# Layer norms between the stages of an eleven-stage program: part of the rows scaled early, inverse deviations by logarithms, ternary last products taken block by block

**Trace summary.** How to read it: one execution, slowest core, us unless ns; L and a number is a source line. 1 busy time by engine, 2 the same in 40 slices (tenths; PEclk the granted TensorE clock), 3 DMA queues, 4 the chain that set the end, 5 groups by cost and what they waited for, 6 DMA issues and landing times.

```text
span 2634.2 us, 41154 instructions
## 1 busy us (share of the span) xinstructions
PE 2412.4 (92%) x14910; PEld 1127.3 (43%) x14910; DVE 1991.6 (76%) x3085; ACT 1466.9 (56%) x2604; POOL 1197.5 (45%) x980
## 2 busy tenths in 40 slices
PE   6799985998869978996899999999999999999897
PEld 4444434453336764675433333333343334333344
DVE  7798876427878855884588988898889987989632
ACT  5586661627648864884455555455545554555462
POOL 2211110405846631763146666566656565666630
PEclk9799998998989989998899999999999999999999
DMA  5000000100000000000100000000000000000000
GB/s 214 1 1 1 1 0 3 55 4 41 33 17 1 2 33 0 2 1 17 45 1 9 9 9 10 9 6 9 9 10 9 9 6 10 9 10 9 5 1 17
DMA packets 21127, 41.99 MB, mean 16 GB/s; under 512 B 10494, under 2 KB 12670, under 8 KB 19772
## 3 DMA queue, kind: packets, MB, share of 16 engines
q1 hardware_dynamic: 20924, 39.35, 4.3%
HBM read 34.90 MB, written 4.45 MB: 15 GB/s over the span
## 4 chain that ended last, share of the span: by engine, by line
PE 78%; DVE 12%; ACT 4%; issue 3%; POOL 1%; DMA 0%; DVEq 0%; POOLq 0%; ACTq 0%; SPq 0%
PE PS L2695 16%; PE PS L2686 15%; PE PS L1242 6%; PE PS L2658 5%; PE PS L686 2%; PE PS L687 2%; PE PS L688 2%; PE PS L2000 2%; DVE NR L2899 2%; PE PS L1224 2%; PE PS L2020 1%; PE PS L2641 1%; PE PS L2035 1%; PE PS L2016 1%; PE PS L1251 1%
## 5 line engine op out<-in xcount | busy, mean ns | idle before, releaser
L2801 ACT ACTIVATE WK<-PS 128x1024 f32<-128x1024 f32 x512 | 496.8, 1022 | 458.3 <-PE PS L2686 450.8
L2978 POOL TENSOR_TENSOR W<-W,WK 128x512 f32<-128x512 f32 x448 | 575.4, 1286 | 385.5 <-DVE W L2917 385.5
L2899 DVE TENSOR_REDUCE NR<-PS 128x2 f32<-128x1024 f32 x512 | 624.9, 1223 | 132.6 <-PE PS L2659 116.5
L2695 PE MATMUL PS<-WK,W 128*64 128x512 f32 x2048 | 494.1, 603 | 0.0
L2686 PE MATMUL PS<-WK 64*128 64x512 f16 (+1 forms) x4096 | 484.0, 376 | 0.6 <-issue 0.6
L2917 DVE TENSOR_TENSOR W<-W,WK 128x512 f32<-128x512 f32 x448 | 341.0, 763 | 9.9 <-ACT WK L2801 9.6
L2686 PEld LDWEIGHTS PS<-WK 64*128 64x128 f16 (+1 forms) x4096 | 199.0, 94 | 220.0 <-ACT WK L2801 6.5
L2695 PEld LDWEIGHTS PS<-WK,W 128*64 128x64 f32 x2048 | 124.1, 136 | 247.1 <-issue 168.8
L2658 PE MATMUL PS<-WK 64*128 64x512 f16 x512 | 195.4, 382 | 4.9 <-DVE NR L2899 4.4
L2234 POOL TENSOR_TENSOR WK<-WK 128x768 f32<-128x768 f32 (+1 forms) x64 | 147.4, 2322 | 113.1 <-DVE WK L2159 113.1
L2659 PE MATMUL PS<-WK 64*128 64x512 f16 x512 | 195.4, 382 | 0.0
(11 more groups left out here) (370 smaller groups left out, 4275.4 us busy)
## 6 DMA issues: line engine op xcount, KB each, us to landing
XB<-l_rdens SPq DMA_DIRECT2D x62, 128.0 KB, 2.9
W<-in_mw SPq DMA_DIRECT2D x8, 512.0 KB, 11.9
W<-in_l2w SPq DMA_DIRECT2D x1, 3114.0 KB, 11.8
W<-in_f1w SPq DMA_DIRECT2D x1, 2816.0 KB, 18.9
W<-in_l3w SPq DMA_DIRECT2D x1, 2816.0 KB, 9.8
W<-in_f3w SPq DMA_DIRECT2D x1, 2816.0 KB, 10.0
W<-in_mw SPq DMA_DIRECT2D x8, 256.0 KB, 12.1
la_second_tables<-W SPq DMA_DIRECT2D x1, 2048.0 KB, 6.3
```

Of the source, the lines that this page charges most:

```text
L2695: m = e.matmul(k.PS[64 * i:64 * i + 64, 4, :], self.V[:, kt, g, :], self.PTB[kt // 2 % 2][:, kt % 2, i, :], start=kt == 0, stop=kt == NT - 1)
L2801: e.activation(self.PTB[kt // 2 % 2][:, kt % 2, :, :], self.k.PS[:, 2 * (kt % 2):2 * (kt % 2) + 2, :], ACT.Exp, scale=1.0 / 64).then_inc(s ...
L2899: e.tensor_reduce(self.PM[ji % 2][:, u // 4, :, u % 4], self.k.PS[:, bk:bk + 2, :], AX.X, ALU.max).then_inc(self.maxes.sem)
L2978: e.tensor_tensor(ac, ac, p, ALU.add).then_inc(self.acc1.sem)
```

**Old kernel.**

| what | value |
|---|---|
| median of 3 runs | 2634.97 us |
| the profiled execution's own time | 2636.03 us |
| its span in the trace | 2634.2 us |
| mean granted TensorE clock | 0.963 |
| PE busy | 2412.4 us (92%) |
| DVE busy | 1991.6 us (76%) |
| ACT busy | 1466.9 us (56%) |
| POOL busy | 1197.5 us (45%) |
| chain that ended last | PE 78%, DVE 12%, ACT 4%, issue 3%, POOL 1% |

**Computes.**

```python
def _layernorm(x, axis=-1, eps=1e-05):
    m = jnp.mean(x, axis=axis, keepdims=True)
    v = jnp.var(x, axis=axis, keepdims=True)
    return (x - m) / jnp.sqrt(v + eps)
...
    # ternary feed-forward (layers 1 and 3)
    h = jax.nn.silu(_tlin(x, w1_w, w1_s)) * _tlin(x, w2_w, w2_s)
    h = jax.nn.gelu(_tlin(h, h1_w, h1_s), approximate=False)
    h = jax.nn.gelu(_tlin(h, h2_w, h2_s), approximate=False)
    return _tlin(h, w3_w, w3_s)          # (h @ w3_w.T) * w3_s
...
    x = L0_attn_query
    x = _layernorm(x + _L0_attn_ref(x, ...))
    x = _layernorm(x + _L0_ffn_ref(x, ...))     # 8 experts
    x = _layernorm(x + _L1_attn_ref(x, ...))    # decay attention
    x = _layernorm(x + _L1_ffn_ref(x, ...))     # ternary
    x = _layernorm(x + _L2_attn_ref(x, ...))    # selective scan
    x = _layernorm(x + _L2_ffn_ref(x, ...))     # two local attention layers, each with a feed-forward
    x = _layernorm(x + _L3_attn_ref(x, ...))    # 16 heads, 4 key heads
    x = _layernorm(x + _L3_ffn_ref(x, ...))     # ternary
    return x
```

**Modification.** The barrier is split: DVE (and ACT) arrive, work on the norm, and wait after it. The inverse deviations of most norms come from ACT as exp(-0.5 ln v) with one Newton step on DVE behind it; the norm of l0 keeps the old way. In five stages (experts, both ternary ones, the last local feed-forward, l3; `early=3`) the first three blocks are normalized by the old three-step way while the stage is still making the fourth, and only the fourth is left for the next stage. Two norms (behind l1 and behind the scan) take logarithms but no early blocks. In the ternary stages POOL multiplies the last weights by their scales once, DVE's multiplication of each last product is gone, and the last products of blocks 0, 1 and 2 are taken between the products of the second hidden layer. The store of x is two DMAs, twelve tiles and four. `LOGS` is preloaded as ACT's table set at the end of these stages.

```diff
@@ -126,7 +126,13 @@
         self.end = k.counter("stage_end", 4)
 
     def meet(self, e):
+        self.arrive(e)
+        self.wait(e)
+
+    def arrive(self, e):
         e.drain().then_inc(self.end.sem)
+
+    def wait(self, e):
         e.wait_ge(*self.end(4))
 
 
@@ -264,15 +270,20 @@
 def rsqrt(k, e, o, v, n, slot, step, at):
 
 
+    rsqrt_guess(k, e, o, v, n, slot, step, at)
+    for r in range(3):
+        e.wait_ge(*step(at + 2 + 3 * r))
+        rsqrt_step(k, e, o, v, n, slot, step, at + 2 + 3 * r)
+    return at + 11
+
+
+def rsqrt_guess(k, e, o, v, n, slot, step, at):
+
     a = k.NR[:, 0, slot:slot + n]
     e.wait_ge(*step(at))
     e.tensor_single_scalar(a.bitcast(I32), v.bitcast(I32), 1, ALU.logical_shift_right).then_inc(step.sem)
     e.wait_ge(*step(at + 1))
     e.tensor_scalar(o.bitcast(I32), a.bitcast(I32), -1.0, 1597463007.0, ALU.mult, ALU.add).then_inc(step.sem)
-    for r in range(3):
-        e.wait_ge(*step(at + 2 + 3 * r))
-        rsqrt_step(k, e, o, v, n, slot, step, at + 2 + 3 * r)
-    return at + 11
 
 
 def rsqrt_step(k, e, o, v, n, slot, step, at):
@@ -285,17 +296,28 @@
     e.scalar_tensor_tensor(out=o, in0=b, scalar=1.5, in1=o, op0=ALU.add, op1=ALU.mult).then_inc(step.sem)
 
 
+LOGS = "natural_log_exp_and_others"
+
+
 class LayerNorm:
 
 
 
-    STEPS = 13
-
-    def __init__(self, k):
-        self.k = k
+
+
+    FIRST = 13
+
+    def __init__(self, k, early=0, logs=True):
+        self.k, self.early, self.logs = k, early, logs
+        self.steps = 5 if logs else 13
         self.added = k.counter("ln_added", NB)
         self.stats = k.counter("ln_stats", 8 * NB)
-        self.step = k.counter("ln_steps", self.STEPS)
+        if early:
+            self.first = k.counter("ln_first_steps", self.FIRST)
+        self.step = k.counter("ln_steps", self.steps)
+        if logs:
+            self.log = k.counter("ln_logs", 1)
+            self.inv = k.counter("ln_inverses", 1)
...
@@ -323,27 +345,83 @@
         for j in range(n * part, n * part + n):
             e.bn_aggr(k.MV[:, b, j, :], k.ST[:, b, j, :]).then_inc(self.stats.sem)
 
+
+
+    def dve_first(self, e):
+
+        self.dve_first_guess(e)
+        for r in range(3):
+            self.dve_first_step(e, r)
+        self.dve_first_offset(e)
+
+    def dve_first_guess(self, e):
+        k, n = self.k, 4 * self.early
+        var, rs, off = self.scales(0, n)
+        e.wait_ge(*self.stats(8 * self.early))
+        e.tensor_scalar(four4(var), k.MV[:, 0:self.early, :, 1], 1e-5, None, ALU.add).then_inc(self.first.sem)
+        rsqrt_guess(k, e, rs, var, n, 0, self.first, 1)
+
+    def dve_first_step(self, e, r):
+        n = 4 * self.early
+        var, rs, off = self.scales(0, n)
+        e.wait_ge(*self.first(3 + 3 * r))
+        rsqrt_step(self.k, e, rs, var, n, 0, self.first, 3 + 3 * r)
+
+    def dve_first_offset(self, e):
+        var, rs, off = self.scales(0, 4 * self.early)
+        e.wait_ge(*self.first(12))
+        e.scalar_tensor_tensor(out=four4(off), in0=self.k.MV[:, 0:self.early, :, 0], scalar=-1.0, in1=four4(rs), op0=ALU.mult, op1=ALU.mult).then_inc(self.first.sem)
+
+    def dve_scale_first(self, e):
+        e.wait_ge(*self.first(12))
+        self.dve_rows(e, 0, 4 * self.early)
+
+    def act_scale_first(self, e):
+        e.wait_ge(*self.first(self.FIRST))
+        self.act_rows(e, 0, 4 * self.early)
+
+
+
+    def act_logs(self, e):
+        var, rs, off = self.scales(4 * self.early, NT)
+        e.wait_ge(*self.step(1))
+        e.activation(rs, var, ACT.Ln).then_inc(self.log.sem)
+        e.wait_ge(*self.log(1))
+        e.activation(rs, rs, ACT.Exp, scale=-0.5).then_inc(self.inv.sem)
+
     def dve_scale(self, e):
+        k, a = self.k, self.early
+        var, rs, off = self.scales(4 * a, NT)
+        e.wait_ge(*self.stats(8 * NB))
+        e.tensor_scalar(four4(var), k.MV[:, a:, :, 1], 1e-5, None, ALU.add).then_inc(self.step.sem)
+        if self.logs:
+            e.wait_ge(*self.inv(1))
+            rsqrt_step(k, e, rs, var, NT - 4 * a, 4 * a, self.step, 1)
+        else:
+            rsqrt(k, e, rs, var, NT - 4 * a, 4 * a, self.step, 1)
+        e.wait_ge(*self.step(self.steps - 1))
+        e.scalar_tensor_tensor(out=four4(off), in0=k.MV[:, a:, :, 0], scalar=-1.0, in1=four4(rs), op0=ALU.mult, op1=ALU.mult).then_inc(self.step.sem)
+        self.dve_rows(e, 4 * a, NT)
+
+    def act_scale(self, e):
+        e.wait_ge(*self.step(self.steps))
+        self.act_rows(e, 4 * self.early, NT)
+
+    def dve_rows(self, e, a, b):
         k = self.k
-        var, rs, off = self.scales()
-        e.wait_ge(*self.stats(8 * NB))
-        e.tensor_scalar(four4(var), k.MV[:, :, :, 1], 1e-5, None, ALU.add).then_inc(self.step.sem)
-        at = rsqrt(k, e, rs, var, 16, 0, self.step, 1)
-        e.wait_ge(*self.step(at))
-        e.scalar_tensor_tensor(out=four4(off), in0=k.MV[:, :, :, 0], scalar=-1.0, in1=four4(rs), op0=ALU.mult, op1=ALU.mult).then_inc(self.step.sem)
-        for t in range(0, NT, 2):
+        var, rs, off = self.scales(0, NT)
+        for t in range(a, b, 2):
             e.tensor_scalar(k.X[:, t, :], k.X[:, t, :], k.MV[:, t // 4, t % 4, 0:1], rs[:, t:t + 1], ALU.subtract, ALU.mult).then_inc(self.even.sem)
 
-    def act_scale(self, e):
...
-        self.ln = LayerNorm(k)
+        self.ln = LayerNorm(k, early=3)
...
@@ -800,6 +878,8 @@
             n = i + 4 + self.AHEAD
             if n < 32:
                 w_high(n // 4, n % 4)
+        self.ln.act_scale_first(e)
+        e.preload_act_table_set(LOGS)
 
     def act_gates(self, e, b):
         e.wait_ge(*self.gtr(b + 1))
@@ -856,6 +936,13 @@
                 self.dve_gate(e, i // 4 - 2)
             if i > 32 and i % 32 == 7:
                 self.dve_rows(e, i // 32 - 1)
+            if i == 105:
+                self.ln.dve_first_guess(e)
+            elif i in (107, 109, 111):
+                self.ln.dve_first_step(e, (i - 107) // 2)
+            elif i == 113:
+                self.ln.dve_first_offset(e)
+        self.ln.dve_scale_first(e)
         self.dve_rows(e, 3)
 
     def dve_gate(self, e, n):
...
@@ -1040,13 +1127,15 @@
 
     def act(self, e):
         k, c, SC = self.k, self.k.c, self.SC
-        self.begin.meet(e)
+        self.begin.arrive(e)
+        self.before.act_logs(e)
+        self.before.act_scale(e)
+        self.begin.wait(e)
         la = SC[:, 5:6]
         e.wait_ge(*self.dec(2))
         e.activation(SC[:, 2:3], SC[:, 1:2], ACT.Exp).then_inc(self.dexp.sem)
         e.wait_ge(*self.dexp(1))
         e.activation(SC[:, 3:4], SC[:, 2:3], ACT.Ln, bias=c("ones", 0, 1)).then_inc(self.dexp.sem)
-        self.before.act_scale(e)
         self.xt.act(e)
         e.wait_ge(*self.dec(4))
         e.activation(self.DT, c("expn"), ACT.Exp, scale=la).then_inc(self.dexp.sem)
...
@@ -1241,24 +1331,35 @@
                 for j, (p, q) in enumerate(((0, 0), (1, 0), (0, 1))):
                     i = e.matmul(k.bank(2 + (n + 2) % 6), wp[p][:, kb, o], src[q][:, kb, s_], start=kb == 0 and j == 0, stop=kb == 3 and j == 2)
             i.then_inc(self.mid.sem)
-        for b in range(NB):
-            e.wait_ge(*self.gelu(20 + 4 * b))
-            if 27 + b > 20 + 4 * b:
-                e.wait_ge(*self.gelu(27 + b))
-            for j in range(4):
-                t = 4 * b + j
-                for kb in range(4):
-                    i = e.matmul(PS[:, 2 + (b + 4) % 6, j * 128:(j + 1) * 128], self.G2[:, kb, t * 128:(t + 1) * 128], self.w3[:, kb, :], start=kb == 0, stop=kb == 3)
-            i.then_inc(self.last.sem)
+            if n in (21, 25, 29):
+                self.pe_last(e, (n - 21) // 4)
+        self.pe_last(e, 3)
+
+    def pe_last(self, e, b):
+
+        k, PS = self.k, self.k.PS
+        e.wait_ge(*self.gelu(20 + 4 * b))
+        if not b:
+            e.wait_ge(*self.w3s(1))
+        if b >= 2:
+            e.wait_ge(*self.ln.added(b - 1))
+        for j in range(4):
+            t = 4 * b + j
+            for kb in range(4):
+                i = e.matmul(PS[:, self.xbanks[b % 2], j * 128:(j + 1) * 128], self.G2[:, kb, t * 128:(t + 1) * 128], self.w3[:, kb, :], start=kb == 0, stop=kb == 3)
+        i.then_inc(self.last.sem)
 
     def act(self, e):
         k, c, f = self.k, self.k.c, self.f
-        self.begin.meet(e)
+        self.begin.arrive(e)
+        self.before.act_logs(e)
+        self.begin.wait(e)
         e.wait_ge(*self.loaded(16))
         for i in range(4):
             q = slice(i * 256, (i + 1) * 256)
             e.activation(self.WP[0][:, q], self.W[:, q], ACT.Copy).then_inc(self.wh.sem)
-        self.before.act_scale(e)
+            if i == 1:
+                self.before.act_scale(e)
         for b in range(NB):
             s_ = slice(b * 512, (b + 1) * 512)
             e.wait_ge(*self.xtr(b + 1))
@@ -1323,12 +1427,11 @@
             e.wait_ge(*self.high1(n + 1))
```

(79 more changed lines are left out.)

**Effect.** The kernel now needs 0.63% less time.

The changed kernel takes 2617.7 us (median of 4 runs, 2615.3 to 2619.1), the kernel before 2634.8 us in the same comparison: ratio 0.9937, 95% interval 0.9919 to 0.9954. It is faster by 17 us.

The account below looks back on a forecast made before the run. PE was taken to wait between stages for a serial chain on DVE and ACT. Savings at the end and at the stage entries and norms summed to 16.7 us, giving 2618.3 us, range 2611 to 2626.

Parts of the forecast that it names:

- The logarithms: In the norms, Ln and Exp on ACT replace old DVE steps; alone predicted to save 0.8 us.
- new chain: In a norm: one step, two ACT operations with hand-overs (0.65 us), three Newton steps, offset; 1.7 us in place of 2.5.
- The end of the kernel: Last norm and store: 3.2 us by chain, 0.7 by multiplication, 2.5 by smaller store, less 1.1 gelu wait: 5.3 us saved.
- the wait of PE for the last gelu: At the kernel's end PE now waits for the last gelu, a cost of 1.1 us; also counted into the scan.
- Into l3: Entry to l3: 3.2 us go, but early work needs 4.3 us and DVE has 3.04 us free; 1.9 us saved.
- Into f3: Entry to ternary f3: early work taken as hidden in a longer wait for the last products; 2.5 us saved.
- into the scan: Entry to the scan: 2.6 us saved, after the same gelu wait as at the end.
- into l1: Entry to l1: 1.2 us saved, as decay constants stay in the chain and the expert loop carries extra DVE steps.
- Into f1: Entry to ternary f1: 0.5 us saved.
- Local attention: Entry to local attention: 0.9 us saved.
- the inner norms: The two inner norms: 0.9 us saved at each.
- The way to the other side: Ln and Exp get different table sets: two loads in nine norms, 23 us, time about 2641 us; slower given 0.03.

**Why the prediction was right in the sum and where its steps missed.**

The prediction was 2618.3 us, the time 2617.7 us. The main cause of the 17 us is the one it named: the serial chain of DVE and ACT at nine norms, on which PE (at the last norm the store) waits, became shorter, by logarithms on ACT and by scaling twelve of the sixteen tiles before the last addition. With the logarithms alone taken out of the changed kernel it took 2629.1 us, 11.4 us more; with the early blocks alone taken out 2623.5 us, 5.8 us more; with both out 2639.9 us, 22.2 us more and 0.2% slower than the kernel before. The two together are worth more than the whole gain. Beside them the smaller last store is worth 2.8 us (from issue to end 5.5 us with one store, 2.7 us with two) and the multiplication that went 0.7 us in each ternary stage. Yet all that is left when both are out costs about 5 us: 1.0 us of gelu wait in each ternary stage, 1.5 us into l1 and 1.7 us into each ternary stage by the new order of work, and about 3.6 us at a lower clock in l1 and at the opening of the scan, less 1.6 us that the end still wins, 0.6 us into the scan, and what single profiles gain inside other stages.

Point by point:

- **The logarithms were mis-sized.** The prediction took the chain from the first step to the offset to shrink by 0.8 us; with sixteen columns it shrank from 2.51 to 1.34 us, with the four that are left behind early blocks to 1.27 us (the old steps on four columns take 2.37 us). With the old steps put back each norm's boundary was 1.1 to 1.2 us longer, two of them more (1.5 us at the second inner norm, 2.0 us into f3). Two steps of the working failed. It set a new chain that counts the offset as a step (1.7 us) against an old one that ends where the offset starts (2.5 us); like for like it had 1.0 us. And it had given the two operations on ACT with their hand-overs 0.65 us, which take 0.5 us: Ln and Exp start 0.23 us apart, each 0.21 us long, and the hand-overs between the engines are 0.04 and 0.03 us.
- **The end of the kernel: 5.3 us predicted, 6.1 us measured** (7.1 us behind the last product, less the 1.0 us that the wait of PE for the last gelu costs; 1.1 us had been put down for that). The difference is the logarithms again, and the last store, for which 2.5 us had been put down and 2.8 us measured.
- **Into l3: 1.9 us predicted.** The mechanism was there: DVE's thirteen small steps and six rows, 4.1 us, didn't fit into its free time, and the last addition came 1.0 us late (1.3 predicted). Behind it the first copy follows 3.1 us sooner (4.05 in place of 7.14 us), and net 2.1 us are won.
- **Into f3 2.5 us predicted, 3.0 measured; into the scan 2.6 us net of the gelu wait, 2.7 measured; into l1 1.2 predicted, 2.0 at the boundary.** The table loads ahead of l1's decay constants are gone too. For l1 extra DVE steps in the experts' loop had been counted as a cost. No such time can be seen: the loop ended 1.0 us earlier than before, and 1.5 us earlier with the early steps taken out, which is within what profiles of one program differ there.
- **Into f1: 0.5 us of gain predicted, 0.5 us lost.** The step that failed took this boundary as a norm with a shorter chain and left out the new order on ACT: its eight rows (3.2 us) now stand between the two halves of the weights. DVE waits 0.6 us for the second half and then needs 2.0 us for it, beside an operation of POOL, where it needed 1.4 us for both halves before; PE's first products wait for that. This is read from the trace, and no run put the order back alone. Into f3 there are only two rows on ACT, and DVE's four operations take 1.4 us as before. With both gains taken out it costs there too, 1.7 us against the kernel before.
- **Local attention 1.3 us and the inner norms 1.2 and 1.5 us** were predicted at 0.9 each: the logarithms again.
- **What the prediction left out: the clock.** Less the two gelu waits, which it had counted, the boundaries (from the last product of a stage to the first of the next, and the end) won 19.2 us by the trace where 16.7 us were predicted, and 2.0 us were given back inside the stages where nothing was predicted. The products that open the scan took 9.2 us at a mean granted clock of 0.75 where before they took 6.9 us at 1.00, and l1 took 1.8 us longer. The total came within 0.6 us because these two errors, boundaries worth more and stages that gave time back, had opposite signs; that is luck.
- **The way to the other side, Ln and Exp in different table sets (23 us lost),** didn't happen: there is no load between them in any norm. At the end of f3 the set is loaded ahead of time, in 1.28 us directly behind the last gelu, while PE makes the last products. The Trainium skill, "ScalarE: Activation LUTs", section "Table sets: the hidden batching unit", says that one named set holds both exponential and logarithm, so that the pair costs one load; the trace agrees, with 0.23 us from the start of one to the start of the other.

Taking the last products of the ternary stages between the others has no gain of its own: it costs a gelu wait of 1.0 us in each stage. It makes room. With these products together at the end again the last addition came 2.6 us late behind DVE's early work, and the kernel took 2623.5 us.

How much of the time inside the stages is clock, and why the clock falls, stays open. The loss at the opening of the scan and inside l1 came again with a single store (2.4 and 1.8 us), and also with both the logarithms and the early blocks out (2.2 and 1.4 us), so it doesn't need the shorter norms. With the early blocks alone taken out the opening of the scan lost nothing, and that is a good part of why they seem to be worth only 5.8 us: with the logarithms out, taking them out too cost 10.8 us, near the 12 us that they save at the boundaries. A gain of 1.5 us in the second local attention did not come again with a single store, and single profiles of these kernels differ by 1 to 4 us in a stage. The runs of the kernel before spread over 6 us (2630.8 to 2636.8 us), at mean clocks of 0.961 to 0.965.

**What to carry to other kernels.**

At a boundary where all engines wait for one small serial chain, count its links: thirteen dependent DVE steps on 16 columns cost 0.21 us each, shift or product, and two functions of ACT with one refining step of three operations replaced eleven of them (first step to offset 2.51 us before, 1.34 us now). Move what can be finished before the last block out of that chain, but first find the hole that it fits into (3.0 us were too few for 4.1 us, and the addition came late). Then look at what the reordering makes wait when the chain isn't shorter: the same change without its two gains was 0.2% slower than before.

**What the runs showed of the hardware.**

- A hand-over between DVE and ACT by semaphore costs little beside the instruction: DVE's step ended at 2612.03 us and ACT's Ln started at 2612.07; Exp ended at 2612.51 and DVE went on at 2612.54.
- The clock behind a wait doesn't follow the wait's length. At the start of the scan PE waits, transposes, and then runs the same sixteen products. Behind a wait of 6.9 us (the kernel before) and of 4.8 us (early blocks taken out) they ran at a granted clock of 1.00 in 6.95 us; behind one of 5.9 us (early blocks and logarithms taken out) and of 2.2 us (the changed kernel) at 0.75 in 9.2 us, and behind one of 4.7 us (last products of the ternary stages together at the end) at 0.81 in 8.5 us. What decides it isn't shown by these runs.
- An operation of DVE on two tensors can take longer while POOL works. In f1 two of 128x256 took 2.0 us while POOL's operations ran, where four took 1.4 us in the kernel before. In l1 one of 128x128 took 3.15 us in place of 1.73 us, and in both kernels it ended 0.15 us behind a long addition of POOL (ends at 392.02 and 391.87 us in the changed kernel, 394.92 and 394.77 us before).
- Stores to HBM: 1 MB took 5.5 us from its issue to the end of the span, a quarter of it, with the rest sent 4.6 us earlier, 2.7 us.
